# Self-loops of a graph layer as weights of a node's own row instead of gather slots, and the attention's product moved beside the first aggregation

### What is the reference?

```python
def _gcn_conv(x, W, b, row, col, norm, n):            # norm = dinv[row] * dinv[col]
    return segment_sum((x @ W)[col] * norm[:, None], row, n) + b

xn = layernorm(x)
h = relu(conv(xn, W1, b1)); h = relu(conv(h, W2, b2)); h = relu(conv(h, W3, b3))
gnn = h @ Wfc + bfc
x = x + gnn + linear_attention(xn) @ W_out + b_out
x = x + moe(layernorm(x))                             # 8 experts, top 2
```

### Which lines change?

Edges whose two ends are the same node get a rank outside of all tiles and a place behind the slot table. The degree products count them in a second set of 49 columns, which VectorE and ScalarE fill from the one-hot columns and a flag. The own row in the accumulator is multiplied with one plus that count: all tiles at once before the first aggregation, and per tile after its store in the first two layers. The even course has 808 slots in 51 steps, and LAG is 3 instead of 6. The attention's product and the addition of the input leave the degree stage and are done per tile within the first layer's updates (the bias is added on VectorE and no longer by three matmuls).

```diff
-STEPS_EVEN, SLOTS_EVEN = 54, 860
+STEPS_EVEN, SLOTS_EVEN = 51, 808
+LOOP = 64
+BY_ACT = 22
...
-    k.slots = nc.dram_tensor("slots", (SLOTS * P, 1), I32, kind="Internal").ap()
+    k.slots = nc.dram_tensor("slots", (SLOTS * P + P * EC, 1), I32, kind="Internal").ap()
...
 def place(k, a):
...
             for i in range(PAIRS):
-                apply(i)
                 placing.degree_products(pe, i)
...
             for i in range(PAIRS):
                 placing.degree_hots(dve, i)
-                if i > 0:
-                    add(i - 1)
-            add(PAIRS - 1)
+                placing.loops_by_vector(dve, i)
...
+            for i in range(PAIRS):
+                placing.loops_by_scalar(act, i)
...
 def rank_edges(k):
...
+            link(dve.tensor_tensor(count[0], src, dst, ALU.is_equal))
+            link(dve.scalar_tensor_tensor(out=hi, in0=count[0], scalar=float(LOOP), in1=hi, op0=ALU.mult, op1=ALU.add))
...
+            link(dve.tensor_scalar(k.loop, hi, float(LOOP), None, ALU.is_ge))
+            link(dve.scalar_tensor_tensor(out=hi, in0=k.loop, scalar=-float(LOOP), in1=hi, op0=ALU.mult, op1=ALU.add))
...
+    def loops_by_vector(self, dve, i):
+        b, (at, end) = i % 2, self.degree_columns(i)
+        dve.wait_ge(self.s_hot, 2 * (i + 1))
+        n = min(BY_ACT, end - at - 1)
+        hot = self.hi_hot[b][:, n:end - at, :]
+        flag = self.k.loop[:, at + n:end].rearrange("p (c a) -> p c a", a=1).to_broadcast([EP, end - at - n, TILES])
+        dve.tensor_tensor(hot[:, :, TILES:2 * TILES], hot[:, :, 0:TILES], flag, ALU.mult).then_inc(self.s_loop[0], 1)
+
+    def loops_by_scalar(self, act, i):
+        b, (at, end) = i % 2, self.degree_columns(i)
+        act.wait_ge(self.s_hot, 2 * (i + 1))
+        for c in range(min(BY_ACT, end - at - 1)):
+            hot = self.hi_hot[b][:, c, :]
+            ins = act.activation(hot[:, TILES:2 * TILES], hot[:, 0:TILES], ACT.Copy, scale=self.k.loop[:, at + c:at + c + 1])
+        ins.then_inc(self.s_loop[1], 1)
...
     def degree_products(self, pe, i):
...
+        for one in self.s_loop:
+            pe.wait_ge(one, i + 1)
         for c in range(end - at):
-            mm = pe.matmul(self.k.bank[4][:, 0:TILES], self.lo_hot[b][:, c, :], self.hi_hot[b][:, c, :],
+            mm = pe.matmul(self.k.bank[4][:, 0:2 * TILES], self.lo_hot[b][:, c, :], self.hi_hot[b][:, c, :],
...
+    def weigh(self, dve, t, stored=1):
+        one = self.k.acc[:, bass.ds(t, 1), :].rearrange("p a n -> p (a n)")
+        dve.wait_ge(self.s_stored, 16 * (t + stored))
+        dve.tensor_scalar(one, one, self.k.own[:, bass.ds(t, 1)], None, ALU.mult).then_inc(self.k.s_own, 1)
+
+    def apply(self, pe, t, s):
+        k = self.k
+        pe.wait_ge(k.s_turned_x, t + 1)
+        if not isinstance(t, int) or t > 0:
+            pe.wait_ge(k.s_mixed, 2 * t)
+        for c in range(KD):
+            mm = pe.matmul(self.A[s][:, D:2 * D], k.mixing[:, D + c * P:D + (c + 1) * P], k.apply_w[:, c * D:(c + 1) * D], start=c == 0, stop=c == KD - 1)
+        mm.then_inc(k.s_applied, 1)
+
+    def mix(self, dve, t, s):
+        k, one = self.k, self.k.mixing[:, 0:D]
+        dve.wait_ge(k.s_x, 16 * (t + 1))
+        dve.tensor_tensor(one, one, k.rb[:, :], ALU.add).then_inc(k.s_mixed, 1)
+        dve.wait_ge(k.s_mixed, 2 * t + 1)
+        dve.wait_ge(k.s_applied, t + 1)
+        dve.tensor_tensor(one, one, self.A[s][:, D:2 * D], ALU.add).then_inc(k.s_mixed, 1)
...
     def sum_all(self, dve, c):
...
-        now = ({6: u.bias, 14: u.finish}, {12: u.finish},
+        now = ({6: u.bias, 12: u.mix, 14: u.finish}, {12: u.finish},
...
-        behind = {2: lambda dve, t, s: u.invert(dve, t), 3: u.normalise, 15: u.score} if layer == 2 else {}
+        behind = ({5: lambda dve, t, s: u.weigh(dve, t)} if layer < 2 else
+                  {2: lambda dve, t, s: u.invert(dve, t), 3: u.normalise, 15: u.score})
...
+        if layer == 0:
+            dve.tensor_tensor(k.acc[:, :, 0:D], k.acc[:, :, 0:D],
+                              k.own[:, :].rearrange("p (t a) -> p t a", a=1).to_broadcast([P, TILES, D]),
+                              ALU.mult).then_inc(k.s_own, 1)
+        dve.wait_ge(k.s_own, 1 + layer * TILES)
         c.over(dve, step)
         dve.wait_ge(self.s_add, c.G0 + c.groups)
         if c.even:
+            if layer < 2:
+                u.weigh(dve, TILES - 2)
             if layer == 0:
                 u.scale(dve, TILES - 1, 0)
             u.bias(dve, TILES - 1, 0)
+            if layer == 0:
+                u.mix(dve, TILES - 1, 0)
...
     def multiply_all(self, pe, c):
...
-        now = ({0: u.turn1, 4: u.lift, 8: u.turn, 12: u.product}, {4: u.turn, 10: u.product},
+        now = ({0: u.turn1, 4: u.lift, 8: u.turn, 10: u.apply, 12: u.product}, {4: u.turn, 10: u.product},
```

More of the change, by code:

```diff
@@ L55 @@
 SHIFT = 7
-assert FULL < EC and 1 << SHIFT == P and GRP == 1 and LAG % 2 == 0 and DEG * PAIRS >= EC
+LOOP = 64
+BY_ACT = 22
+assert FULL < EC and 1 << SHIFT == P and GRP == 1 and TILES <= LOOP and SLOTS_EVEN % BATCH == 0 and DEG * PAIRS >= EC
 class Core:
@@ L108, in allocate @@
     k.dinv, k.mean, k.rstd = sb("dinv", [P, TILES]), sb("mean", [P, TILES]), sb("rstd", [P, TILES])
+    k.own = sb("own", [P, TILES])
     k.stats = sb("stats", [P, TILES, 6])
@@ L121, in allocate @@
     k.mixing = sb("mixing", [P, 512])
+    k.s_x, k.s_applied, k.s_mixed, k.s_resid, k.s_turned_x = (sem(f"attention_{x}") for x in (
+        "x_loaded", "applied", "added", "stored", "turned_x_kept"))
     k.s_norm, k.s_row, k.s_turned, k.s_kept, k.s_logit, k.s_scored, k.s_root, k.s_first = (sem(f"score_{x}") for x in (
@@ L152, in allocate @@
     k.s_tick, k.s_meet, k.s_decoded = sem("tick"), sem("all_engines_met"), sem("slots_decoded")
+    k.s_own = sem("own_rows_weighted")
+    hots = 2 * DEG * (P + 2 * TILES) // 2
+    k.loop = k.work[:, hots:hots + EC]
+    k.fixed = k.work[:, hots + EC:TILES * P + 3 * EC]
 def load(k, a):
@@ L269, in __init__ @@
         self.negmax, self.ones = (spare[0:1, at:at + 64].bitcast(BF16) for at in (260, 324))
-        self.rb = spare[0:1, 388:772].bitcast(BF16).rearrange("p (a n) -> p a n", a=3)
-        self.rest = k.stage[0:1, 0:D]
         self.maxima, self.max = spare[:, 772:772 + self.BLOCKS], spare[:, 786:787]
@@ L274, in __init__ @@
         (self.s_turned, self.s_kept, self.s_keys, self.s_reduced, self.s_row, self.s_negated,
-         self.s_projected, self.s_split, self.s_summed, self.s_preset, self.s_query, self.s_bias) = (k.sem(f"context_{x}") for x in (
+         self.s_projected, self.s_split, self.s_summed, self.s_preset) = (k.sem(f"context_{x}") for x in (
              "turned", "kept", "keys", "reduced", "max_row", "negated", "projected", "split", "summed",
-             "preset", "query_weights", "bias"))
+             "preset"))
     def xT(self, t, c):
@@ L337, in preset @@
             pool.memset(v[:, P:P + 1], 1.0).then_inc(self.s_preset, 1)
[L339 to L349, removed]
     def turn_max(self, pe):
@@ L362, in negate @@
         act.activation(self.queries, self.k.bank[7][:, D:2 * D], ACT.Copy, scale=float(DH) ** -0.5
-                       ).then_inc(self.s_query, 1)
+                       ).then_inc(self.s_negated, 1)
     def project(self, pe, t):
@@ L367, in project @@
             pe.wait_ge(self.s_negated, 1)
-            pe.wait_ge(self.s_preset, 4)
+            pe.wait_ge(self.s_preset, 5)
             pe.wait_ge(self.s_kept, TILES)
@@ L407, in place @@
     krec = k.key_sum[:, 0:1]
[L408 to L414, removed]
+    k.apply_w = apply_w
+    s_norm, s_kept, s_product = (sem(f"mix_{x}") for x in ("normalised", "kept", "product"))
     with nc.Block() as block:
@@ L418, in _ @@
         def _(act):
-            act.activation(placing.numbers, k.iota[:, :], ACT.Copy).then_inc(placing.s_numbers, 1)
+            act.activation(placing.numbers, k.iota[:, :], ACT.Copy).then_inc(placing.s_deg, 1)
             act.wait_ge(s_norm, 1)
@@ L485, in _ @@
         def _(sp):
[L486 to L506, removed]
             sp.wait_ge(placing.s_scaled, TILES)
@@ L550, in _ @@
             sp.wait_ge(s_zero, 1)
-            sp.dma_start(k.slots.rearrange("(p c) a -> p (c a)", p=P), k.slot_row[:, :].bitcast(I32)).then_inc(s_empty, 16)
+            sp.dma_start(k.slots[0:SLOTS * P, :].rearrange("(p c) a -> p (c a)", p=P), k.slot_row[:, :].bitcast(I32)).then_inc(s_empty, 16)
             sp.wait_ge(s_empty, 16)
@@ L555, in _ @@
         def _(pool):
+            pool.iota(pos, pattern=[[P * P, EC]], base=P - 1 + SLOTS * P, channel_multiplier=P,
+                      allow_small_or_imprecise_dtypes=True).then_inc(context.s_preset, 1)
             context.preset(pool)
-            context.split_bias(pool)
         @block.vector
@@ L566, in _ @@
             dve.memset(k.slot_row[:, :], 0.0).then_inc(s_zero, 1)
-            dve.tensor_tensor(k.rb[:, :], k.rb[:, :], k.bfc[:, :], ALU.add).then_inc(context.s_bias, 1)
```

(85 more changed lines are left out.)

### What did one profiled run look like?

How to read it: one execution, slowest core, us unless ns; L and a number is a source line. 1 busy time by engine, 2 the same in 40 slices (tenths; PEclk the granted TensorE clock), 3 DMA queues, 4 the chain that set the end, 5 groups by cost and what they waited for, 6 DMA issues and landing times. The chain is left out here.

```text
span 4735.7 us, 76529 instructions
## 1 busy us (share of the span) xinstructions
PE 3948.6 (83%) x12898; PEld 1963.1 (41%) x12899; DVE 2810.5 (59%) x5210; ACT 2122.6 (45%) x5525; POOL 3080.7 (65%) x3241
## 2 busy tenths in 40 slices
PE   3679799787777777789999999889998999859993
PEld 1445344344444444233333333324443344346662
DVE  7999888334444444456666666456666666654444
ACT  1630799444444444344444444344455545422231
POOL 0037777677777777677777777677777777634441
PEclk9666899689999999999999999999999999979997
DMA  2012100333333333577777777677777787621115
GB/s 79 0 32 75 59 0 0 118 114 118 118 119 118 118 118 118 148 214 223 223 221 223 222 223 223 178 211 220 222 221 221 221 256 222 199 89 61 59 60 184
DMA packets 284240, 693.03 MB, mean 146 GB/s; under 512 B 63836, under 2 KB 118042, under 8 KB 284156
## 3 DMA queue, kind: packets, MB, share of 16 engines
q0 software_dynamic: 202080, 590.64, 42.6%
q1 hardware_dynamic: 71280, 90.33, 5.6%
q10 hardware_dynamic: 10796, 11.14, 0.7%
HBM read 627.01 MB, written 65.78 MB: 146 GB/s over the span
## 5 line engine op out<-in xcount | busy, mean ns | idle before, releaser
L1181 POOL DMA_INDIRECT sb_work<-feats,sb_index x2580 | 2448.7, 949 | 849.1 <-issue 715.5
L1259 PE MATMUL bank<-sb_work 128*128 128x512 f32 (+1 forms) x5160 | 2249.2, 558 | 316.5 <-DMA sb_work<-feats,sb_index 260.4
L1205 DVE TENSOR_TENSOR sb_acc<-sb_acc,bank 128x512 f32 (+1 forms) x2580 | 1542.0, 598 | 1314.0 <-PE bank L1259 933.7
L1259 PEld LDWEIGHTS bank<-sb_work 128*128 128x128 f32 x5160 | 909.3, 198 | 1471.2 <-DVE sb_acc L1205 816.4
L1306 ACT ACTIVATE sb_work<-sb_iota,sb_slot_row 128x128 f32<-128x128 f32 x2580 | 819.4, 388 | 306.4 <-PE bank L1259 299.9
L1290 ACT ACTIVATE sb_index<-sb_slot_dst 128x8 int32 (+1 forms) x324 | 64.7, 201 | 1135.1 <-PE bank L1259 1124.8
L814 POOL DMA_INDIRECT slots<-sb_work x410 | 395.6, 965 | 130.0 <-issue 121.9
L1309 ACT ACTIVATE sb_work<-sb_work,sb_ones 128x512 f32<-128x512 f32 x645 | 465.5, 722 | 20.9
L1066 PE MATMUL bank<-sb_wts,sb_stage 128*128 128x512 f32 (+1 forms) x1176 | 460.3, 535 | 2.9 <-ACT sb_stage L1035 2.9
L783 PE MATMUL bank<-sb_work 128*128 128x440 f16 x1700 | 330.2, 350 | 34.4 <-DVE sb_work L770 21.3
L1066 PEld LDWEIGHTS bank<-sb_wts,sb_stage 128*128 128x128 f32 x1176 | 230.1, 196 | 211.2 <-issue 194.5
(11 more groups left out here) (262 smaller groups left out, 2903.4 us busy)
## 6 DMA issues: line engine op xcount, KB each, us to landing
sb_work<-feats,sb_index POOLq DMA_INDIRECT x2580, 3.6
feats<-sb_acc SPq DMA_DIRECT2D x98, 256.0 KB, 3.7
sb_work<-results SPq DMA_DIRECT2D x6, 1792.0 KB, 16.8
slots<-sb_work POOLq DMA_INDIRECT x410
feats<-sb_acc SPq DMA_DIRECT2D x1, 6272.0 KB, 22.8
sb_stage<-resid SPq DMA_DIRECT2D x49, 128.0 KB
y_rows<-sb_wts SPq DMA_DIRECT2D x49, 128.0 KB, 3.3
sb_acc<-in_x SPq DMA_DIRECT2D x1, 6144.0 KB
```

The costliest lines, as they stand in the source:

```text
L1181: pool.indirect_dma_start(out=self.ring[:, s, 0:self.width], out_offset=None, in_=k.feats[self.layer][:, :], in_offset=bass.IndirectOffset ...
L1205: dve.tensor_tensor(k.acc[:, bass.ds(t, 1), 0:self.width], k.acc[:, bass.ds(t, 1), 0:self.width], k.bank[j % self.BANKS][:, 0:self.width]. ...
L1259: pe.matmul(k.bank[j % self.BANKS][:, 0:self.width], self.hot[:, j, :], self.ring[:, j, 0:self.width], start=True, stop=True).then_inc(sel ...
```

### What were the times without the change?

| what | before |
|---|---|
| median of 3 runs | 4740.11 us (4737.11 to 4750.47) |
| profiled execution, its own time | 4737.43 us |
| span of the profile | 4735.7 us |
| busy over the span: TensorE, VectorE, ScalarE, GpSimd | 3948.6, 2810.5, 2122.6, 3080.7 us |
| 360 to 420 us (degrees and attention): TensorE, VectorE, ScalarE, GpSimd | 55.89, 60.00, 0.00, 45.27 us; clock 0.58 |
| 600 to 660 us (slot table): the same | 57.30, 49.92, 56.51, 45.48 us; clock 1.00 |
| 3140 to 3900 us (third aggregation): the same | 688.57, 495.94, 372.97, 576.17 us; clock 1.00 |

### Did it help?

The kernel now needs 3.4% less time.

The changed kernel takes 4581.31 us (median of 4 runs, 4580.1 to 4582.49) against 4741.32 us before: a ratio of 0.9663 with a 95% interval of 0.9651 to 0.9675, or 160 us less. The profiled execution has a span of 4578.3 us, 157.4 us less than the one before.

A forecast was written before the change was run, and what follows sets the result against it. GpSimd's gather issue, 1.25 us per slot, was taken to set the pace in all three aggregations. 4740 - 195 + 10 + 5 + 16 + 4 = 4580 us, 8 times in 10 between 4552 and 4612.

The forecast's parts named there:

- the prediction's term: All three aggregations: 52 slots fewer per layer at 1.25 us per gather, 3 x 52 x 1.25 = 195 us saved.
- The added work fits into the steps: Aggregations: the added work per tile (0.7 us multiply; first layer also additions, matmuls, a copy) fits into 20 us steps.
- The degree stage: Degree stage: VectorE's work stays about equal, but waits for products add 0.7 us for each of 25 pairs, 16 us.
- Ranking: Ranking of the edges: four added instructions cost 4 us.
- The first weighing: Multiplying all own rows before the first sums: 12,544 elements per partition, about 13 us on VectorE, 5 us left unhidden.
- the ring's 5 us: First aggregation's start: the ring of 16 gathers hides most of the 13 us first weighing, leaving 5 us.
- The seams: Between layers: VectorE waits for the store of the last tile but one, about 5 us at each of two, 10 in all.
- The slower course that was named: All layers: if slot counts miss 808 slots or lag 3, uneven course with 880, near 5,500 us; slower overall 0.04.

### Why was the prediction right, and where its steps missed?

**The main cause.** The kernel became 160 us faster because each aggregation gathers 808 slots instead of 860, and GpSimd, which sets the pace in all three, starts one gather about every 1.25 us. Dropping the loops' slots alone from the kernel before (which leaves their messages out) took it from 4743.2 to 4547.8 us, 195.4 us less; the prediction's term, the slots saved times the price of a gather, was 3 x 52 x 1.25 = 195 us. Putting 52 empty slots per layer back into the changed kernel, each reading different rows, took it from 4581.3 to 4797.0 us, slower than before; there the slots explain 195 of 215.7 us, and gathers of 965 instead of 955 ns about the rest, for a reason that stays open. In both runs the number of steps and the lag changed with the slots; what tells the slots from them is that the pace of a gather stayed while the number fell: with the slots dropped alone the three aggregations are 194.4 us shorter, 1.246 us for each of 156 gathers.

**The added work fits into the steps.** It was forecast that the weighing of a tile and the attention's product hide beside the gathers. They do: the first aggregation runs at 1.253 us per gather with them and at 1.248 us before, the second at 1.258 and 1.250 us. Against the kernel with the loops' slots dropped alone, which has none of that work, the first aggregation is 1.2 us longer when the held gather (below) is put aside, and the second 0.5 us. VectorE went from 507 to 523 us of busy time in the same 820 us and is not the limit. The attention's move brought nothing either: the degree stage, which it left, became longer, for the reason below. Without the counting of loops that stage took 158.3 us for 173.8 before, but the first gather still came at 846.66 us, for 846.77 before.

**The degree stage, forecast 16 us longer, became 12.9 us longer, by another course than told.** The step said that VectorE loses 16.5 us of additions, gains about as much, and then waits 0.7 us in each of 25 pairs for products that hang on ScalarE. Its own figures, 5.4 us of ScalarE and 3.5 us of products against 7.6 us, leave 1.3 us; it charged half of that to a pair and did not say why. The trace shows 2.3 us of such waits in all, since ScalarE's 22 instructions (about 5.1 us) and the products (2.9 us) just fit under VectorE's next comparisons and flagged columns. What was missed is the last pair, which has no next one: 6.08 us of standing still. VectorE's own stretch over the 25 pairs grew by 6.7 us. Without the counting the stage took 158.3 us, so the counting is worth 28.4 us there where the prediction's terms made 33 (16 us of waits and 17 us of work). And that run showed a bound that the prediction didn't name: the first gather waits for the later of the slot products and GpSimd's scatters, which there ended at 835.2 us while VectorE waited 16.11 us for the table that they write, and only 17.3 of those 28.4 us reach it. Ranking was put at 4 us and took 2.9.

**The first weighing was mis-sized and its mechanism was wrong.** This is the multiplication of all own rows by their weights ahead of the first sums. The step put the instruction of 12,544 elements at 13 us, which is right (13.28 us, though the division behind it, 3221 ns for 3009 elements, gives 1.07 ns and not 1.05, and the comparisons have 2956 elements on average), and said that the ring of 16 gathers hides most of it and 5 us are left. Instead GpSimd itself stopped: the gather that it was issuing took 12.82 us, until 0.81 us after VectorE's instruction had ended, and 11.9 us were lost. Cut into 49 pieces, the same multiplication held no gather (1.04 us each), but GpSimd then waited 5.76 us for the full ring, and the kernel took 4578.8 us, only 2.5 us less, which is within the spread of the two. So the ring's 5 us is close to what the full ring costs once the hold is gone, and what the changed kernel pays is the hold. The Trainium skill's page "SBUF — State Buffer", section "SBUF: two separate sides", states that VectorE and GpSimd share one pair of ports as an exclusive lock, taken for a whole instruction, among others by a VectorE instruction with two SBUF inputs against a GpSimd one that reads SBUF. The trace agrees: the weighing has two SBUF inputs, the gather reads its row numbers from SBUF, and it ended 0.81 us after the weighing. The gather that started 0.02 us after the weighing did was not held, though (0.95 us), only the next one.

**The seams, forecast 10 us, cost 5.6, and only in part by the wait that was named.** A seam is the time from the last gather of a layer to the first of the next. The step said that VectorE waits about 5 us at each seam for the store of the last tile but one. The wait is there, but 2.26 us and 2.17 us long. The first seam is 5.9 us longer than before, and about half of that is TensorE's clock, which the step did not have: after 3.85 us without a product, TensorE did the first products of the last tile at a granted clock of 0.50 (the lower of its two levels, 1.2 GHz) where it had been 1.00 before. The same dense products took 9.76 us in place of 6.78, 3.0 us more. Against the run with the loops' slots dropped alone the seams are 2.6 and 2.3 us longer. Against the kernel before, the second seam is even: 24.95 for 25.20 us, since the shorter course gave 2.6 us back there (22.61 us with the slots dropped alone). At the first one it gave nothing (28.31 for 25.01 us): there, too, the last eight products took 5.40 us for 3.70, at a granted clock of 0.61 and then 0.78, which is 1.7 of the 3.3 us. Why the clock fell at that seam in these two kernels and not in the one before stays open.

**The sum.** Forecast 4580 us, measured 4581.3. The large term, 195 us, came out at 195.4 in the run with the loops' slots dropped alone; in the profiled execution of the whole change the aggregations gave 192.9 us when the held gather is put aside. What is given back was forecast as 16, 4, 5 and 10 us (35 together); the runs show 12.9, 2.9, 11.9 and 5.6, with 1.4 in the rest of the front and 0.8 behind the last gather (35.5). So the small terms agree in sum and not one by one: the first weighing was 7 us too cheap, the seams 4 us and the degree stage 3 us too dear. That the sum came within 1.3 us is luck; that it came near is not, as the large term is right in size and in mechanism. The slower course that was named, the uneven one with 880 slots, wasn't taken: 2424 gathers are 3 x 808. Its price, near 5,500 us, was not measured.

### What carries over to other kernels?

Where one engine issues small transfers at a fixed pace (here one gather every 1.25 us), price a change by the number of those transfers and by little else, and look at the ends of stages for what it gives back: the last buffer of a pipeline, a wait for one store, one long set-up instruction, and the clock that TensorE is granted there (the same four products took 3.78 us at 0.50 and 1.98 us at 1.00). Here a VectorE instruction of 13.28 us with two operands in SBUF held a gather for 12.82 us; put such a one where no gather is being issued, and expect the next limit (here the full ring, 5.76 us) to take a good part of what cutting it saves. When empty work is put back to price it, its addresses have to look like the real ones: 54 us lay between gathers of one row and gathers of different rows.

### What was not expected of the hardware?

Gathers whose 128 rows are all the same row were slow: with the empty slots reading row 0 the DMA engines were busy 0.92 of the time at 94 GB/s and GpSimd started one gather in 1.58 us, and the kernel took 4851.3 us, for 4797.0 us with different rows. One gather was held for 12.82 us by one VectorE instruction of 13.28 us, while beside 49 short ones it took 1.04 us. At the first seam TensorE's granted clock was 0.50 in the changed kernel and 1.00 before, for the same products. And one run, that with the empty slots reading different rows, had GpSimd's gathers and scatters about 1% longer (965 for 955 ns, 984 for 971), for a reason that stays open.
